# Expert part of a transformer layer: outer norm by way of the inner norm, y low part from PSUM, the next expert's chain at other steps

**Trace summary.** One profiled execution on the slowest core, in us unless ns is written; L12 is line 12 of the kernel. 1 busy time (PEld: TensorE's weight loads), 2 busy tenths in 40 slices (PEclk: granted clock), 3 DMA queues, 4 the chain that ended last, 5 costly groups with the idle time before them and its releaser, 6 DMA issues.

```text
span 655.5 us, 9840 instructions
## 1 busy us (share of the span) xinstructions
PE 612.8 (93%) x3024; PEld 512.2 (78%) x3024; DVE 502.8 (77%) x919; ACT 405.1 (62%) x694; POOL 305.5 (47%) x343
## 2 busy tenths in 40 slices
PE   1789999999999999999999999999999999999994
PEld 0568888877888877888887888878887877878783
DVE  4799967879867789957788868777677777767765
ACT  2667354666435674526574435588786878778853
POOL 2775402567403765404865002845554544536333
PEclk9999999999999999999999999999999999999998
DMA  8400100204000103001005005243343443444202
GB/s 267 147 11 28 37 1 0 65 0 129 1 1 29 37 0 128 0 0 63 1 32 162 1 2 176 72 154 129 98 128 103 137 146 96 133 126 143 77 0 98
DMA packets 39328, 48.49 MB, mean 74 GB/s; under 512 B 2048, under 2 KB 36352, under 8 KB 39168
## 3 DMA queue, kind: packets, MB, share of 16 engines
q1 hardware_dynamic: 38144, 46.47, 21.7%
q10 hardware_dynamic: 1152, 1.63, 0.9%
HBM read 38.65 MB, written 9.44 MB: 73 GB/s over the span
## 4 chain that ended last, share of the span: by engine, by line
PE 69%; DVE 14%; issue 8%; ACT 4%; POOL 4%; DMA 2%; SPq 0%; DVEq 0%; ACTq 0%; POOLq 0%
PE A L56 15%; PE A L58 14%; PE A L57 14%; PE W L56 7%; PE W L58 7%; PE W L57 7%; DVE kt L1075 2%; DMA u<-in_uvw 2%; PE W L1530 2%; DVE xa_lo L1216 2%; DVE v_lo L1056 2%; DVE kn_lo L1061 1%; ACT kn_hi L674 1%; DVE h_lo L1221 1%; POOL xres L506 1%
## 5 line engine op out<-in xcount | busy, mean ns | idle before, releaser
L674 ACT ACTIVATE kn_hi<-kt 128x512 fp32r<-128x512 f32 x64 | 40.5, 632 | 109.3 <-DVE kt L1075 104.9
L56 PE MATMUL A<-kn_hi,v_lo 128*128 128x512 f32 x256 | 100.4, 392 | 2.3 <-DVE kn_lo L1061 2.1
L58 PE MATMUL A<-kn_hi,v_hi 128*128 128x512 f32 x256 | 99.7, 389 | 0.0
L57 PE MATMUL A<-kn_lo,v_hi 128*128 128x512 f32 x256 | 99.6, 389 | 0.0
L1221 DVE TENSOR_TENSOR h_lo<-h,h_hi 128x512 fp32r<-128x512 f32 x64 | 57.0, 893 | 27.8 <-ACT h L824 27.6
L569 POOL TENSOR_TENSOR w_lo<-w_raw,w_hi 128x512 fp32r<-128x512 f32 x32 | 47.1, 1474 | 65.7 <-ACT w_hi L851 65.7
L823 ACT ACTIVATE h_hi<-A,b1c 128x512 fp32r<-128x512 f32 x64 | 44.8, 699 | 36.0 <-PE A L58 36.0
L1070 DVE SCALAR_TENSOR_TENSOR kt<-W,bias 128x512 f32<-128x512 f32 x64 | 43.8, 685 | 28.4 <-PE W L58 27.8
L56 PEld LDWEIGHTS A<-kn_hi,v_lo 128*128 128x128 f32 x256 | 48.0, 188 | 15.1 <-issue 3.1
L1061 DVE TENSOR_TENSOR kn_lo<-kt,kn_hi 128x512 fp32r<-128x512 f32 x64 | 48.6, 759 | 13.6 <-ACT kn_hi L674 11.4
L56 PE MATMUL A<-xa_hi,w_lo 128*128 128x512 f32 x128 | 52.0, 406 | 6.0 <-DVE xa_lo L1216 5.8
(11 more groups left out here) (183 smaller groups left out, 1761.2 us busy)
## 6 DMA issues: line engine op xcount, KB each, us to landing
w_raw<-in_w SPq DMA_DIRECT2D x16, 1024.0 KB, 5.4
xres<-in_x SPq DMA_DIRECT2D x8, 512.0 KB, 3.5
x_dram<-xres SPq DMA_DIRECT2D x8, 512.0 KB, 2.9
xf<-x_dram SPq DMA_DIRECT2D x16, 256.0 KB, 3.6
xr<-x_dram SPq DMA_DIRECT2D x16, 256.0 KB, 2.8
out<-xr SPq DMA_DIRECT2D x14, 256.0 KB, 2.3
xin<-in_x SPq DMA_DIRECT2D x3, 1024.0 KB, 5.8
u<-in_uvw SPq DMA_DIRECT2D x1, 1152.0 KB, 13.2
```

The source lines that it names most:

```text
L56: nc.tensor.matmul(out, w_lo, x_hi, start=start, stop=False)
L57: nc.tensor.matmul(out, w_hi, x_lo, start=False, stop=False)
L58: return nc.tensor.matmul(out, w_hi, x_hi, start=False, stop=stop)
L674: nc.scalar.activation(kn_hi[:, n % KR, :], kt[:, n % 2, :], ACT.Copy).then_inc(kn_hi_ready, 1)
```

**Timings so far.**

- timed runs, median: 658.07 us
- span of the profiled execution: 655.5 us
- PE busy: 612.8 us (93%)
- DVE busy: 502.8 us (77%)
- ACT busy: 405.1 us (62%)
- POOL busy: 305.5 us (47%)
- 540 to 560 us, of 20.00: PE, DVE, ACT, POOL busy: 19.12, 13.87, 16.58, 7.82 us

**Task.**

```python
x = x + _layernorm(attn(_layernorm(x)))                       # first part, 4 x 1024 x 256
x = x + _layernorm(ffn(_layernorm(x)))                        # second part

def ffn(x):                                                   # x is the outer norm of the stream
    x_flat = x.reshape(N, Dx)                                 # N = 4096, Dx = 256
    x_attn = _layernorm(x_flat, ln_g, ln_b) @ attn_w + attn_b + x_flat      # inner norm
    g = x_attn.reshape(2, 8, 256, Dx)                         # 8 experts, 512 tokens each
    h = gelu(einsum('metd,edf->metf', g, w1) + b1)            # 256 -> 1024
    y = einsum('metf,efd->metd', h, w2) + b2                  # 1024 -> 256
    return gelu(y @ next_w + next_b)
```

**Change tried.** The outer norm of a row is the inner norm (before gain and shift) times one factor of that row. `outer` (ScalarE), the buffer x4, its eight transposes per expert and their ScalarE eviction go. Instead GpSimd makes `ratio`, a DMA writes its 512 floats to DRAM and another reads them back into all partitions, and VectorE multiplies the transposed inner norm in PSUM by that row (`x4_turned`). The low part of y is taken by VectorE straight from PSUM, and the float32 copy y32 goes. Several calls move to other steps: statistics and factors two experts ahead, `turn` from step 4 and 6 to step 3, `attn` from step 7 to step 6 (both of the next expert), `next_bias` from step 2 to step 3, the split of xa ahead of step 7, and the last two `down` of an expert are no longer interleaved by column.

```diff
...
+                    if f in (4, 5) and not last:
+                        turned(e + 1, f - 4)
+                    if f == KF - 1 and not last:
+                        xa_high(e + 1, 0)
+                        xa_high(e + 1, 1)
                     hidden(e, f)
                     if f == 0 and not first:
-                        y_evict(e - 1, 1)
+                        y_high(e - 1, 0)
+                        y_high(e - 1, 1)
...
-                    if f == 4:
-                        outer(e + 1)
-                    if f == 5:
-                        turned(e + 1, 0)
-                        turned(e + 1, 1)
...
-                    if f == 6:
-                        turned(e + 1, 2)
-                        turned(e + 1, 3)
...
+            def x4_turned(e, k):                               # VectorE
+                dve.wait_ge(l5_staged, 2 * e + k + 1)
+                dve.wait_ge(ratio_loaded, 16 * (e + 1))
+                nc.vector.tensor_tensor(xa[:, k, :], turn_bank(e, k)[:, :], ratio_row[:, :], ALU.mult
+                                        ).then_inc(x4T_ready, 1)
...
                 for f in range(KF):
                     if f == KF - 1 and not last:
-                        xa_sum(e + 1, 0)
+                        xa_low(e + 1)
                     h_low(e, f)
...
-                    if f == 2 and not first:
+                    if f == 2 and not first:
+                        w1_low(e, 3)
+                    if f == 3 and not first:
                         dve.wait_ge(out_ready, e - 1)
                         next_bias(e - 1, 0)
                         next_bias(e - 1, 1)
+                    if f in (4, 5) and not last:
+                        l5_low(e + 1, f - 4)
+                        x4_turned(e + 1, f - 4)
                     if f == 4 and not first:
                         gstats(e - 1)
-                    if f == 5 and not last:
-                        l5_low(e + 1)
-                    if f == 5 and not first:
+                    if f == 6 and not first:
                         gnorm(e - 1)
+                    if f == 6 and not last:
+                        xa_sum(e + 1, 0)
+                        xa_sum(e + 1, 1)
                         w1_low(e + 1, 0)
...
                 for f in range(KF):                            # TensorE
                     if f:
                         up(e, f)
-                    if f == KF - 1 and not last:
-                        pe.wait_ge(l5_staged, 2 * (e + 2))
+                    if f == 6 and not last:
                         attn(e + 1)
...
                     if f >= 2:
                         down(e, f - 2)
                     if f == 2 and not first:
                         pe.wait_ge(x4T_ready, 2 * (e + 1))
                         next_layer(e - 1)
-                    if f == 4:
-                        pe.wait_ge(xa_staged, 2 * (e + 1))
+                    if f == 3 and not last:
+                        pe.wait_ge(g_biased, 2 * e)
                         turn(e + 1, 0)
                         turn(e + 1, 1)
-                    if f == 6:
-                        pe.wait_ge(g_biased, 2 * e)
-                        turn(e + 1, 2)
-                        turn(e + 1, 3)
-                down_last(e, 0)
-                if not last:
-                    up(e + 1, 0)
-                down_last(e, 1)
+                if last:
+                    down_last(e, 0)
+                    down_last(e, 1)
+                else:
+                    down(e, KF - 2)
+                    up(e + 1, 0)
+                    down(e, KF - 1)
```

More of the change, by code:

```diff
@@ L101, in program @@
         graw6, gmv = sb("graw6", [P, TH, 6]), sb("gmv", [P, TH, 2])
-        e1, e2, e3, e4, e5, e6 = (sb(n, [P, TH, 1]) for n in ("e1", "e2", "e3", "e4", "e5", "e6"))
+        e1, e2, e3, e4, e5, ratio = (sb(n, [P, TH, 1]) for n in ("e1", "e2", "e3", "e4", "e5", "ratio"))
         warm = sb("warm", [P, 1])
@@ L161, in program @@
             ("nw_hi", [P, KH, H], f32r), ("nw_lo", [P, KH, H], f32r))
-        w2_hi, w2_lo, h_hi, h_lo, h32, y32, y_hi, y_lo, g = region(
+        w2_hi, w2_lo, h_hi, h_lo, h32, y_hi, y_lo, g = region(
             attending, end,
@@ L165, in program @@
             ("h_hi", [P, HR, HALF], f32r), ("h_lo", [P, HR, HALF], f32r), ("h32", [P, 2, HALF], f32),
-            ("y32", [P, KH, HALF], f32), ("y_hi", [P, KH, HALF], f32r), ("y_lo", [P, KH, HALF], f32r),
+            ("y_hi", [P, KH, HALF], f32r), ("y_lo", [P, KH, HALF], f32r),
             ("g", [P, TH, H], f32))
@@ L172, in program, with turn_bank, before @@
         HB, Y, M = A[0:2], A[2:4], [W[2], W[3], W[0], W[1]]
-        def bank(e, m):
-            return M[m % KH] if is_first(e) else M[m]
+        def turn_bank(e, k):
+            return M[k] if is_first(e) else M[KH + k]
+        def before(e, f):
+            return 0 if is_first(e) and f == 0 else KF * e + f - 1
         uvw_raw = u[:, :, :].rearrange("p e t -> p (e t)")[:, 0:KH * (2 * E + S)].rearrange(
@@ L343, in load_x, with spread_ratio @@
                 sp.wait_ge(l5_ready, e)
-                sp.wait_ge(x4_ready, e)
                 for m in range(2):
                     sp.dma_start(xf[:, 2 * m:2 * m + 2, :], xe_v[m, e]).then_inc(xf_loaded, 16)
+            def spread_ratio(e):
+                wait_apart(sp, (x0_loaded, 16), (ratio_ready, e + 1), (ratio_loaded, 16 * e))
+                with nc.allow_non_contiguous_dma(reason="512 floats, one for each token"):
+                    sp.dma_start(ratios_v, ratio[:, :, 0]).then_inc(ratio_stored, 16)
+                wait_apart(sp, (x0_loaded, 16), (ratio_stored, 16 * (e + 1)), (x4T_ready, 2 * e))
+                sp.dma_start(ratio_row[:, :], ratios.partition_broadcast(P)).then_inc(ratio_loaded, 16)
             def load_w1(e):
@@ L396, in _ @@
             load_residual(0)
-            sp.wait_ge(x2_stored, 32 * B)
-            load_x(2)
+            spread_ratio(2)
+            load_x(3)
             load_w1(2)
@@ L401, in _ @@
             store(0)
-            with sp.Fori(2, NX - 1) as e:
-                load_residual(e - 1)
-                load_x(e + 1)
+            load_residual(1)
+            spread_ratio(3)
+            sp.wait_ge(x2_stored, 32 * B)
+            with sp.Fori(2, NX - 2) as e:
+                load_x(e + 2)
                 load_w1(e + 1)
@@ L407, in _ @@
                 store(e - 1)
+                load_residual(e)
+                spread_ratio(e + 2)
+            load_w1(NX - 1)
+            load_w2(NX - 1)
+            store(NX - 3)
             load_residual(NX - 2)
@@ L570, in w2_low, with expert @@
                                         ALU.subtract).then_inc(w2_ready, 1)
-            def expert(e, first, last):
+            def expert(e, first, last, ahead):
                 if first:
@@ L588, in expert @@
                     w2_low(e + 1, 0)
+                if ahead:
+                    factors(e + 2)
+                if not last:
                     w2_low(e + 1, 1)
@@ L607, in _ @@
             stage2(B - 1, False)
[L608 to L612, removed]
+            expert(0, True, False, True)
+            expert(1, False, False, True)
+            with pool.Fori(2, NX - 2) as e:
+                expert(e, False, False, True)
+            expert(NX - 2, False, False, False)
+            expert(NX - 1, False, True, False)
             for t in range(TH):
@@ L785, in stage2, with turned @@
                         xn(b + 1, 3)
[L787 to L810, removed]
+            def turned(e, k):
+                act.wait_ge(etr_done, 2 * e + k + 1)
+                act.wait_ge(attn_done, 2 * e)
+                act.wait_ge(l5T_ready, 2 * e)
+                gain, shift = col[:, C_FG + k:C_FG + k + 1], col[:, C_FB + k:C_FB + k + 1]
+                nc.scalar.activation(l5_hi[:, k, :], turn_bank(e, k)[:, :], ACT.Identity, bias=shift, scale=gain)
+                nc.scalar.activation(l5T[:, k, :], turn_bank(e, k)[:, :], ACT.Identity, bias=shift, scale=gain
+                                     ).then_inc(l5_staged, 1)
             def xa_high(e, d):
@@ L820, in hidden @@
                     act.wait_ge(down_done, KF * e + f - HR + 1)
-                act.wait_ge(h_ready, KF * e + max(f - 1, 0))
+                act.wait_ge(h_ready, before(e, f))
                 b = b1c[:, bass.ds(e * KF + f, 1)]
@@ L860, in expert @@
                     if f == 0 and not first:
-                        y_evict(e - 1, 1)
+                        y_high(e - 1, 0)
+                        y_high(e - 1, 1)
                         w2_high(e, 1)
-                        w1_high(e, 2)
+                    if f == 1 and first:
+                        act.wait_ge(kv_done, 16 * B)
+                        w2_high(e, 0)
+                        w2_high(e, 1)
                     if f == 1:
[L865 to L869, removed]
+                        if not first:
+                            w1_high(e, 2)
+                        w2_high(e, 2)
```

(164 more changed lines are left out.)

70 lines of the change are left out of this document (32 added, 38 removed).

**Estimate beforehand.** TensorE was taken to bound the expert part. Experts 1 to 6 lose 3.1 and win 1.86 us each, +7.5; expert 0 wins 1 to 1.9, attention 1: called +4 to +5 net, yet forecast 661.5 us, range 655.5 to 667.

**Effect.** Change in run time: +3.5%.

The changed kernel takes 680.84 us (median of 4 runs, 679.74 to 682.53) against 657.52 us (656.86 to 658.36) for the kernel before, ratio 1.0354, 95% interval 1.0339 to 1.0368. (A fourth run moved the median of the kernel before from 658.07 us.) That is 23.3 us more, where 3.4 us were forecast.

A forecast was written before the change was run, and what follows sets the result against it.

The forecast's parts named there:

- TensorE no longer transposes x4 (1.03 us per expert) and no longer waits for xa's split: Expert part and last attention stage: 1.86 us less in each of experts 0 to 6, plus 1.03, about 14 us.
- TensorE stands 2.1 us for the PSUM banks in six experts: Step 3, experts 1 to 6: turn waits about 2.1 us each for banks that next_bias empties behind h_low(3).
- `attn` waits about 1 us for the second low part of l5, from VectorE's order alone: Step 6, experts 1 to 6: the low part ends about 1 us after TensorE has finished up(6).
- The ratio's way through DRAM has most of an expert's time and should not be waited for: Ratio's store and load through DRAM, in each expert: claimed to cause no wait; no size given.
- The clock was left out of the sum: Expert part: waits counted at their own lengths, 2.1 and 1 us; no term for a falling clock.
- The attention stage: Last attention stage: claimed a gain of about 1 us, from 1.03 us of x4 transposes removed there.
- Expert 0 wins 1 to 1.9 us: Expert 0: claimed to have no bank wait and so to win about 1 to 1.9 us.
- The sum itself: Whole kernel: +7.5 us in experts 1 to 6, less expert 0's and the attention stage's gains, +4 to +5 net.
- The strongest way to the other side: Experts 1 to 6: attn waits for nothing, only 2.1 us against 1.86 remain; about 656.5 us; chance of faster 0.2.

**Why the prediction was wrong.**

**The main cause.** The change puts two holds on every expert. One is a round through DRAM of about 33 us: statistics of the expert after next, factors, 8.2 us to store 512 ratios, 5.9 us to load them into all partitions, the multiply, the small product `attn`, the rest of the expert, the next statistics. The other is a wait of TensorE at step 3, 2.0 us in six experts, for the PSUM banks that `next_bias` empties. An expert takes 33.3 us instead of 30.4. Against 680.8 us with the change and 657.5 us before, the kernel took 673.2 us with one ratio row for all experts and the bank wait kept (the round cut), 694.9 us with `next_bias` back at step 2 and the round kept, and 660.7 us with both edits. So cutting the round alone gives back 7.6 us, and shortening the bank wait then 12.6 us more. Each hold also costs by the clock: with only the round or only the bank wait kept TensorE ran 60 and 31 matmuls at half clock in the experts, 0.43 us apart instead of 0.23, and none with both off.

**TensorE no longer transposes x4 (1.03 us per expert) and no longer waits for xa's split: right.** Both went; the forecast counted some 14 us for them, and the traces give 8.2 and 5.8.

**TensorE stands 2.1 us for the PSUM banks in six experts: right in its length.** The transposes at step 3 wait for `next_bias`, which stands behind h_low(3), and this gave 12.2 us in six, 2.03 each; hidden (1.27), the low part (0.6) and two adds (1.28) follow one another with nothing between. Its cost was more than its length: put alone into the kernel before, the same order and wait cost 28.1 us, of which the profile shows 18.4 as the wait and about 7 as half clock.

**`attn` waits about 1 us for the second low part of l5, from VectorE's order alone: right for that part.** With one row for all experts this wait was 0.1 to 0.9 us.

**The forecast said: "The ratio's way through DRAM has most of an expert's time and should not be waited for". This step failed.** No sum stood behind it. The statistics are taken at the end of an expert and the row is wanted at step 4 of the next; with both holds off 18.1 us lie between the two. The way takes 20.5 us in the trace: 6.3 us from the statistics to the store's issue, 8.2 for the store, 5.9 for the load. With the change VectorE waited for the row in five experts, and the wait of `attn` was 10.3 us in six; with one row for all experts it was 3.5 us. That the length of the round is what holds shows best with `next_bias` at step 2: with the store made once only, and the load of the row kept for every expert, the kernel fell from 694.9 to 660.6 us.

By the Trainium skill (page "DMA: Bandwidth & Descriptors", section "Rules for kernel authors") an access with a non-contiguous last dimension becomes one descriptor for each element. The trace agrees: with the ratios stored once the main queue has 39,824 packets instead of 43,520, which is 528 packets for each store of 2 KB (512 floats).

**The clock was left out of the sum: this failed too, and by the trace it is the largest missing term.** The forecast took every wait at its own length. The granted clock was full in all experts before; with the change it is 0.91 in five stretches of 20 us (at 400, 440, 460, 540 and 580 us), and 39 matmuls at half clock, 1.2 of 2.4 GHz, cost 7.8 us. In the profiled executions no kernel whose waits in experts 1 to 6 stayed at 1.03 us or below had any there.

**The attention stage: wrong sign.** A gain of 1 us was forecast. The trace of the changed kernel has there, and before,

```profile
399.09 0.66 DVE L1075 SCALAR_TENSOR_TENSOR kt<-kt 128x512 f32<-128x512 f32 x1
400.45 0.69 DVE L1061 TENSOR_TENSOR kn_lo<-kt,kn_hi 128x512 fp32r<-128x512 f32 x1 [0.70 <-ACT kn_hi L701]
401.19 0.50 PE L56 MATMUL A<-kn_hi,v_lo 128*128 128x512 f32 x1 [1.99 <-DVE kn_lo L1061]
```

```profile
396.12 0.66 DVE L1075 SCALAR_TENSOR_TENSOR kt<-kt 128x512 f32<-128x512 f32 x1
397.47 0.69 DVE L1061 TENSOR_TENSOR kn_lo<-kt,kn_hi 128x512 fp32r<-128x512 f32 x1 [0.70 <-ACT kn_hi L674]
```

(first the changed kernel, then before): the last low part of the scores comes 3.0 us later, behind two multiplies by the row (1.28 us together) and the statistics of expert 1 (1.40 and 0.38 us) that now stand in this stage. TensorE waited 1.99 us for it, and this wait stayed in all five kernels made from the changed one. It was not undone by itself.

**Expert 0 wins 1 to 1.9 us: too much.** `attn` stands still there as well, 1.37 us in all five kernels:

```profile
429.07 0.47 PE L56 MATMUL W<-l_hi,aw_lo 128*128 128x512 f32 x1 [1.37 <-issue]
```

The profile names no releaser; the second low part of l5 ended at 428.97, behind the last norm of the attention part and the split of the next layer's weights. That leaves some 0.3 us of the gain (1.03 of transposes and 0.68 of xa's wait, less 1.37). Behind the last expert TensorE waits 1.2 us longer than before (3.01 against 1.79 us), which the forecast did not have. These waits outside the six experts are a good part of the 3.1 to 3.7 us by which the best kernels made from the changed one still trail the kernel before.

**The sum itself.** The terms as written (7.5 less 1 to 1.9 less 1) give 4.6 to 5.5 us; the forecast calls them 4 to 5 and then says 661.5 us, 3.4 above the kernel before. The direction was right, and two of the waits behind it; the size was not.

**The strongest way to the other side** (nothing waits for the low parts, 656.5 us) did not come about either: even with both holds off, a wait of 0.7 us for the banks and of 0.9 us for l5's low part per expert eat what the transposes and the old xa wait give, and an expert takes 30.5 us against 30.4.

**What to carry to other kernels.**

Work taken off engines with slack is paid for if its replacement adds a way that closes on itself: add up the whole round from the point where its input is made to where its result is used and on to the next input, and hold the sum against the time of one iteration, not against the free time at one spot. Where two holds set the pace together, taking one away can even lose time, so judge such an edit only with the other one off. On TensorE near 100% busy, count a wait of about two us or more above its length, because half-clock matmuls may follow.

**What the runs showed of the hardware.**

- A store of 512 floats from 128 partitions into DRAM, element by element, took 8.6 us from issue to landing in the median (7.9 to 10.9). The load of that row into all partitions took 3.9 to 6.5 us in the six experts of the changed kernel where x, w1 and w2 (in the last of them w1 and w2) were issued right behind it, and 3.1 to 3.3 us in seven experts where no store preceded it and those loads came at least 4 us later. Which of the two differences makes it shorter was not separated.
- The clock does not fall behind every wait of one length: behind bank waits of 1.9 to 2.1 us it fell in three of six experts with the change and in four of six with one ratio row; in or behind waits of 3.65 us and more six times out of six. In the changed kernel it fell behind a wait of `attn` of 1.92 us and not behind those of 2.39 and 2.97 us.
- `inner` (l5, the inner norm), four VectorE tensor_scalar operations, takes 1.39 us in the kernel before, where GpSimd only makes factors beside it, and 4.31 us in the changed kernel, where three weight subtractions of GpSimd run beside it:

```profile
513.91 4.34 POOL L594 TENSOR_TENSOR w_lo<-w_raw,w_hi 128x512 fp32r<-128x512 f32 x3
```

```profile
514.42 4.31 DVE L1195 TENSOR_SCALAR l<-xf,xmv,e 128x256 f32<-128x256 f32 x4
```

By the Trainium skill (page "SBUF — State Buffer", section "SBUF: two separate sides") the pair of ports that VectorE and GpSimd share is an exclusive lock, so that the one that comes second is blocked for the other's whole instruction; the trace agrees, with three of the four operations at 1.38 us beside GpSimd's and the fourth, behind them, at 0.41. h_low(2) starts later for it, and with `next_bias` at step 2 and one ratio row it follows `inner` at once (538.28 us), then `next_bias` (538.88), for which TensorE waits 0.74 us.
